# Attention's 66 turns written out in place of a loop: constant waits, fixed addresses, no increments behind register waits

## Chip, cores and metric

The kernel runs on one core of a Trainium2 chip. The metric is device time in microseconds for one execution; before the change the median of three runs is 1326.93 us.

## What is computed

Four layers in a row, each added to its input (x is 8 x 128 x 512, fp32):

```python
x = x + _L0_cond_ref(x, ...)          # quantised 512x512 projection with a low-rank part
x = x + _L1_cond_ref(x, ...)          # projection with one of 8 adapters per batch
x = x + _L2_cond_ref(x, Wq, Wk, Wv, Wo, q_norm_w, k_norm_w, k_cache, v_cache, block_table, cache_seqlens)
x = x + _L3_cond_ref(x, W, b, coeff, mask)
```

The third is attention, and it takes most of the time:

```python
q = _rope(_rmsnorm(x @ Wq.T, q_norm_w), pos)       # 32 heads of 128
k = _rope(_rmsnorm(x @ Wk.T, k_norm_w), pos)       # 8 heads of 128
v = x @ Wv.T
k_all = concat(k_cache[block_table], k)            # 512 cached keys + 128 new
v_all = concat(v_cache[block_table], v)
scores = where(valid, q @ k_all.T / sqrt(128), -1e30)
out = (softmax(scores) @ v_all) @ Wo.T
```

## The kernel before

Attention goes over 8 groups of heads (G) times 8 batches (B), 64 steps. A step is one key head with its four query heads (R = 4), 128 queries and 640 keys. Every fp32 product is made of three fp32r matmuls over a high and a low half of each operand (`passes`). The high half is a rounded copy, mostly from ACT (`ptH`, `kH`, `qH`, `xH`, `wH`, `oH`), the low half is full minus high, from DVE (`rest`, one line of the profile, L410) or from POOL (`wL`, `vL`).

The steps are pipelined by hand over turns. Turn n scores step n (`works`), begins step n + 1 (`begins`: projections, rotary, key and query transposes), ends step n - 1 (`ends`: the transposed probabilities times the values) and puts out step n - 2 (`outs`). There are 66 turns beside a first one numbered -1. Each engine has its own program of a turn, in a fixed written order, and semaphores between them; there is no scheduler. TensorE's order in a full turn is: `score(0)`, `turn_probs` of block 1, `project_kv`, two heads of `project_out`, `score(1)`, the other two heads, `score(2)`, block 2 and `times_values(0)`, `score(3)`, `project_q`, block 3, `times_values(1)`, block 4, `times_values(2)`, `turn_new_keys`, `times_values(3)`, `turn_queries`, `times_values(4)`, and block 0 of the step just scored.

What the other engines do in the places that matter here:

- DVE: `masked_max(h)` (L430, then the bias, L436, from two small SBUF tiles) for each head; `q_w`, `q_w`, `q_u` (L475, L477, L479) from the projected queries; then the low halves of blocks 3 and 4, of the cached keys (`kL` from `k_raw` and `kH`), the new keys and the queries (`qL`).
- ACT: the exponential of each head (L341), the high halves, `qH` (L385).
- POOL: `vH`, `vL`, the new key's rotary and norm (ending in `k_rot`, L291), `normalise(0)`, `normalise(1)` (L258), the low half of a slice of weights (`wL`, L300), `normalise(2)`, the sum `q_u` (L305), `normalise(3)`, then `q_mean` and `q_inv` (L311, L313).

Turns -1, 0, 1 and 62 to 65 are written out; turns 2 to 61 are 30 passes of a loop of two turns. Inside the loop the turn's number is a register, so semaphore values and the moving addresses (weights, rotary rows, x) are registers too. A wait through `hold` on POOL, ACT and DVE is there followed by an increment of a semaphore that nobody waits for. SP has a loop of four turns of its own that copies the pages.

Of the kernel before, what the change touches and what calls it, by code (L numbers as in the profile page):

```python
# [18 lines left out]
R = 4  # L19
# [6 lines left out]
JT = KEYS // P  # L26
# [63 lines left out]
def attention(nc, acc, xTs, qA, qB, kA, kB, ident, key_no, late_from, pages, wH, wL, wr, wall, kv_cache,  # L90
# [8 lines left out]
    with ctx:  # L99
# [73 lines left out]
        act_passed, pool_passed, dve_passed = sem("act_passed"), sem("pool_passed"), sem("dve_passed")  # L173
# [28 lines left out]
        @block.sync  # L202
        def _(sp):
            copy_pages = page_copier(nc, sp, pages, kv_cache, gathered, pages_copied)

            def load_pages(m, p, slot, times):

                wait(sp, cache_lo, m - 1)
                wait(sp, v_lo, m - 1)
                sp.wait_ge(pages_copied[slot], 16 * NPAGE * times)  # L210
                sp.dma_start(k_raw[p][:, :].rearrange("d (j s) -> d j s", j=NPAGE),
                             gathered[slot, 0, :].rearrange("(j d s) -> d j s", j=NPAGE, d=P)).then_inc(kv_in[p], 16)
                sp.dma_start(v_raw[p][:, :, :],
                             gathered[slot, 1, :].rearrange("(t k d) -> k t d", t=KT, k=P)).then_inc(kv_in[p], 16)

            def load_weights(m):


                wait(sp, w_lo, m - LEAD)
                sp.dma_start(wr[:, :], wall[bass.ds(m, 1), :, :].rearrange("o p n -> (o p) n")  # L220
                             ).then_inc(w_in, 16)

            def turn(i, r):
                n = i * RING + r
                copy_pages(n + 3, (r + 3) % RING)
                load_pages(n + 2, r % 2, (r + 2) % RING, i + (r + 2) // RING + 1)
                sp.wait_ge(kv_in[r % 2], 32 * (i * (RING // 2) + r // 2 + 1))
                load_weights(n + LEAD + 1)

            load_pages(0, 0, 0, 1)  # L230
            load_pages(1, 1, 1, 1)
            load_weights(LEAD)
            turn(0, 0)
            with sp.Fori(0, (STEPS - 4) // RING) as i:
                for r in range(1, RING + 1):
                    turn(i, r)
            load_pages(STEPS - 1, 1, (STEPS - 1) % RING, STEPS // RING)
            for p in range(2):
                sp.wait_ge(kv_in[p], 32 * STEPS // 2)

        @block.gpsimd
        def _(pool):
# [8 lines left out]
            def turn(n, p, outs, ends, works, begins):  # L251
# [3 lines left out]
                def normalise(h):  # L255

                    hold(pool, pool_passed, inv_ok, n * R + h + 1)
                    done = Gp.tensor_scalar(prob[p][:, h, :], prob[p][:, h, :], den_inv[p][:, h:h + 1], 1.0,  # L258
                                            ALU.mult, ALU.mult)
                    if h == R - 1:  # L260
                        done.then_inc(normed, 1)

                if works:

                    if outs:
                        hold(pool, pool_passed, pv_done, (n - 1) * JT)
                    hold(pool, pool_passed, kv_in[p], 32 * (n // 2 + 1))
                    rounded(vH[p][:, KT, :], kv[p][:, 1, :]).then_inc(v_hi, 1)
                    rounded(vH[p][:, 0:KT, :], v_raw[p][:, :, :]).then_inc(v_hi, 1)
                    hold(pool, pool_passed, v_hi, (n + 1) * 2)  # L270
                    Gp.tensor_tensor(vL[p][:, KT, :], kv[p][:, 1, :], vH[p][:, KT, :].bitcast(FP32), ALU.subtract)
                    Gp.tensor_tensor(vL[p][:, 0:KT, :], v_raw[p][:, :, :], vH[p][:, 0:KT, :].bitcast(FP32),
                                     ALU.subtract).then_inc(v_lo, 1)
                if begins:
# [4 lines left out]
                    hold(pool, pool_passed, k_sq, m + 1)  # L279
                    Gp.tensor_scalar(k_mean[:, :], k_sum[:, :], 1.0 / P, EPS, ALU.mult, ALU.add).then_inc(k_mean_ok, 1)  # L280
                    hold(pool, pool_passed, k_turned, m)
# [3 lines left out]
                    hold(pool, pool_passed, k_mean_ok, m + 1)  # L285
                    Gp.tensor_tensor(k_inv[:, :], k_mean[:, :], halves[:, 0:1], ALU.pow).then_inc(k_inv_ok, 1)
                    hold(pool, pool_passed, k_parts, (m + 1) * 3)
                    Gp.tensor_tensor(k_u[:, :], k_u[:, :], k_w[:, :], ALU.add).then_inc(k_added, 1)
                    hold(pool, pool_passed, k_added, m + 1)
                    hold(pool, pool_passed, k_inv_ok, m + 1)  # L290
                    Gp.tensor_scalar(k_rot[:, :], k_u[:, :], k_inv[:, 0:1], 1.0, ALU.mult, ALU.mult  # L291
                                     ).then_inc(k_ready, 1)
                if works:
                    normalise(0)
                    normalise(1)

                    if not isinstance(n, int) or n < STEPS - 2:
                        at = bass.ds(((n + LEAD) % (2 * CHUNKS)) * CHUNK, CHUNK)
                        hold(pool, pool_passed, w_hi, n + 1)
# [8 lines left out]
                if begins:  # L308

                    hold(pool, pool_passed, sums_ok, m + 1)  # L310
                    Gp.tensor_scalar(q_mean[:, :], q_sums[:, :], 1.0, P * EPS, ALU.mult, ALU.add).then_inc(q_mean_ok, 1)  # L311
                    hold(pool, pool_passed, q_mean_ok, m + 1)
                    Gp.tensor_tensor(q_inv[q][:, :], q_mean[:, :], halves[:, :], ALU.pow).then_inc(q_inv_ok, 1)  # L313

            steps(pool, turn)

        @block.scalar
        def _(act):
            A = nc.scalar
            def place_row(m, parity):  # L320


                hold(act, act_passed, q_done, m - 1)
                A.copy(xH[parity][:, :, :], xTs[:, :, bass.ds((m % B) * P, P)]).then_inc(x_hi, 1)

            def turn(n, p, outs, ends, works, begins):
# [18 lines left out]
                if begins and (not isinstance(m, int) or m + 1 < STEPS):  # L345
                    place_row(m + 1, p)
# [14 lines left out]
                if works:  # L361
                    soft(1)
                    if not isinstance(n, int) or n < STEPS - 2:

                        at = bass.ds(((n + LEAD) % (2 * CHUNKS)) * CHUNK, CHUNK)
                        hold(act, act_passed, w_in, 16 * (n + 1))
# [10 lines left out]
                if begins:  # L377

                    hold(act, act_passed, kv_in[q], 32 * (m // 2 + 1))
# [22 lines left out]
            steps(act, turn)  # L402

        @block.vector
        def _(dve):
# [11 lines left out]
            def turn(n, p, outs, ends, works, begins):  # L417
# [8 lines left out]
                def masked_max(h):  # L426

                    s = scores[h % 2][:, :, 0:HALF]
                    hold(dve, dve_passed, scored, n * R + h + 1)
# [3 lines left out]
                    if h == 0:  # L433
                        hold(dve, dve_passed, q_inv_ok, n + 1)
# [8 lines left out]
                if works:  # L443
                    hold(dve, dve_passed, late_ok, n + 1)
                    masked_max(0)
                if begins and (not isinstance(m, int) or m + 1 < STEPS):
# [56 lines left out]
            steps(dve, turn)  # L503

        @block.tensor
        def _(pe):
            def turn(n, p, outs, ends, works, begins):
# [3 lines left out]
                def score(h):  # L511
# [6 lines left out]
                    if not (isinstance(n, int) and n == 0 and h < 2):  # L518
# [116 lines left out]
            steps(pe, turn)  # L635
# [796 lines left out]
```

## Time and profile before

| | us |
|---|---|
| median of 3 runs | 1326.93 |
| lowest and highest of them | 1326.3, 1327.28 |
| the profiled execution | 1329.55 |
| its span, first to last instruction | 1327.7 |
| TensorE matmuls busy | 1238.0 (93%) |
| DVE, POOL, ACT busy | 989.0, 923.2, 782.4 |

TensorE's mean granted clock over the span is 0.992. The profile names engines PE (TensorE matmuls), PEld (its weight loads), DVE, ACT, POOL and SP; Lnn is a line of the kernel. Busy times of matmuls overlap a little, since their ends are modelled; what counts is when each one starts.

### The profile page before, as it was taken

To read this page: it belongs to the slowest core of one execution; us is meant where nothing else is said; L and a number is where in the kernel's file an instruction comes from. 1 tells how busy PE (TensorE), PEld (TensorE's weight loads), DVE (VectorE), ACT (ScalarE), POOL (GpSimd) and SP (SyncE) were. 2 spreads that over 40 slices of the span, in tenths; PEclk is the share of its full clock that TensorE was granted. 3 is DMA by queue.
4 is the path that set the end of the run, shared out by engine and by line. 5 is a ranking of instruction groups with operands and counts; after the bars stand their busy time and mean duration, and the time that the engine had idled before them with its cause. 6 is when DMAs were issued, how large, how long until landed. Compare 5 with 4: busy or idle time off the path is not lost. (4 is left out here: it accounts for less than half of the span.)

```text
span 1327.7 us, 31091 instructions
## 1 busy us (share of the span) xinstructions
PE 1238.0 (93%) x6992; PEld 1042.9 (79%) x6992; DVE 989.0 (74%) x2202; ACT 782.4 (59%) x1624; POOL 923.2 (70%) x1289
## 2 busy tenths in 40 slices
PE   2199789999999999999999999999999999999978
PEld 0178678888888888888888888888888888888757
DVE  7557477787778777877787778777877787778733
ACT  3133456666666666666666666666666666666544
POOL 5775377777777777777777777777777777777511
PEclk9999899999999999999999999999999999999999
DMA  4031323333333232333333333323333333332035
GB/s 172 22 103 54 81 71 84 81 82 80 82 81 81 70 77 75 82 81 82 81 82 80 82 81 81 75 72 78 80 82 80 82 81 82 80 82 55 0 129 197
DMA packets 235048, 108.99 MB, mean 82 GB/s; under 512 B 152593, under 2 KB 218386, under 8 KB 234770
## 3 DMA queue, kind: packets, MB, share of 16 engines
q1 hardware_dynamic: 235026, 108.73, 32.0%
q8 instruction: 9, 0.15, 0.1%
q14 instruction: 13, 0.11, 0.0%
HBM read 106.55 MB, written 35.65 MB: 107 GB/s over the span
## 5 line engine op out<-in xcount | busy, mean ns | idle before, releaser
L341 ACT ACTIVATE prob<-scores,bias,q_inv 128x640 f32<-128x640 f32 x256 | 226.7, 886 | 319.7 <-DVE bias L436 319.7
L410 DVE TENSOR_TENSOR ptL<-turned,ptH 128x512 fp32r<-128x512 f32 x320 | 217.0, 687 | 91.5 <-ACT ptH L334 88.6
L258 POOL TENSOR_SCALAR prob<-prob,den_inv 128x640 f32<-128x640 f32 x256 | 231.9, 906 | 39.8 <-DVE den_inv L441 39.8
L430 DVE CUSTOM_DVE_ANT_0 scores<-scores,late 128x640 f32<-128x640 f32 x256 | 211.8, 828 | 53.5 <-PE scores L60 44.6
L536 PE MATMUL turned<-ident,prob 128*128 128x128 f32 x1280 | 195.8, 276 | 0.3 <-DVE ptL L410 0.2
L536 PEld LDWEIGHTS turned<-ident,prob 128*128 128x128 f32 x1280 | 155.0, 141 | 40.5 <-issue 21.7
L334 ACT CAST ptH<-turned 128x512 fp32r<-128x512 f32 x320 | 176.2, 583 | 15.7 <-PE turned L536 15.7
L60 PE MATMUL p_q<-wH,xH 128*128 (+1 forms) x512 | 178.6, 349 | 2.8 <-DVE xL L410 2.3
L60 PE MATMUL p_q<-wH,xL 128*128 (+1 forms) x512 | 173.7, 339 | 0.0
L60 PE MATMUL p_q<-wL,xH 128*128 (+1 forms) x512 | 173.7, 339 | 0.0
L60 PE MATMUL scores<-kH,qH 128*128 128x320 f32 x512 | 165.0, 322 | 4.5 <-ACT prob L341 2.0
L60 PE MATMUL p_o<-ptH,vH 128*128 128x512 f32 x320 | 154.2, 482 | 6.3 <-DVE ptL L410 2.3
L60 PE MATMUL scores<-kH,qL 128*128 128x320 f32 x512 | 158.7, 310 | 0.0
L60 PE MATMUL scores<-kL,qH 128*128 128x320 f32 x512 | 158.7, 310 | 0.0
L305 POOL TENSOR_TENSOR q_u<-q_u,q_w 128x512 f32<-128x512 f32 x64 | 83.4, 1304 | 65.8 <-DVE q_u L479 65.8
L60 PE MATMUL p_o<-ptL,vH 128*128 128x512 f32 x320 | 126.7, 396 | 0.0
L60 PE MATMUL p_o<-ptH,vL 128*128 128x512 f32 x320 | 126.1, 394 | 0.0
L60 PEld LDWEIGHTS scores<-kH,qH 128*128 128x128 f32 x512 | 96.7, 189 | 23.3 <-issue 8.3
L60 PEld LDWEIGHTS p_q<-wH,xH 128*128 128x128 f32 x512 | 98.1, 192 | 11.6 <-DVE xL L410 2.5
L60 PEld LDWEIGHTS p_q<-wL,xH 128*128 128x128 f32 x512 | 97.8, 191 | 10.5
L60 PEld LDWEIGHTS p_q<-wH,xL 128*128 128x128 f32 x512 | 98.0, 191 | 7.9
L60 PEld LDWEIGHTS scores<-kH,qL 128*128 128x128 f32 x512 | 96.9, 189 | 8.1
(213 smaller groups left out, 2906.1 us busy)
## 6 DMA issues: line engine op xcount, KB each, us to landing
gathered<-in_kv_cache SPq DMA_DIRECT2D x1024, 32.0 KB, 2.1
wr<-in_wall SPq DMA_DIRECT2D x71, 320.0 KB, 3.1
k_raw<-gathered SPq DMA_DIRECT2D x64, 256.0 KB, 3.6
v_raw<-gathered SPq DMA_DIRECT2D x64, 256.0 KB, 3.9
raw_mask<-in_mask SPq DMA_DIRECT2D x8, 1024.0 KB, 5.5
acc<-in_x SPq DMA_DIRECT2D x1, 2048.0 KB, 10.5
xTs<-in_xT SPq DMA_DIRECT2D x1, 2048.0 KB, 14.9
out<-y SPq DMA_DIRECT2D x8, 256.0 KB, 2.2
```

Of the source, the lines that this page charges most:

```text
L60: return nc.tensor.matmul(o, l, r, start=start, stop=stop)
L258: done = Gp.tensor_scalar(prob[p][:, h, :], prob[p][:, h, :], den_inv[p][:, h:h + 1], 1.0, ALU.mult, ALU.mult)
L305: Gp.tensor_tensor(q_u[:, :, :], q_u[:, :, :], q_w[:, :, :], ALU.add).then_inc(q_ready, 1)
L334: A.copy(ptH[j % 3][:, :], turned[BANK[j]][:, :]).then_inc(pt_hi, 1)
L341: A.activation(prob[p][:, h, :].rearrange("p (a k) -> p a k", a=2), scores[h % 2][:, :, 0:HALF], ACT.Exp, bias=bias[p][:, h:h + 1], scale= ...
L410: return V.tensor_tensor(o, full, high.bitcast(FP32), ALU.subtract)
L430: V.tensor_tensor_reduce(out=s, in0=s, in1=late[:, :, :], scale=1.0, scalar=LOWEST, op0=ALU.subtract, op1=ALU.max, accum_out=row_max[:, h: ...
L536: last = nc.tensor.transpose(turned[BANK[j]][:, h * P:(h + 1) * P], prob[buffer][:, h, j * P:(j + 1) * P], ident[:, :])
```

## The change

`steps` becomes a Python loop that writes out every turn with n as a plain number, on TensorE, DVE, ACT and POOL; SP's loop is written out too. Semaphore values and addresses are then constants. `hold` becomes `wait`, so the increments behind the waits go, and with them three semaphores.

```diff
-        def hold(engine, passed, semaphore, value):
-
-
-            if isinstance(value, int):
-                wait(engine, semaphore, value)
-                return
-            engine.wait_ge(semaphore, value)
-            engine.sem_inc(passed, 1)
-
-        def steps(engine, turn):
-
-            turn(-1, 1, False, False, False, True)
-            turn(0, 0, False, False, True, True)
-            turn(1, 1, False, True, True, True)
-            with engine.Fori(1, STEPS // 2 - 1) as i:
-                turn(i * 2, 0, True, True, True, True)
-                turn(i * 2 + 1, 1, True, True, True, True)
-            turn(STEPS - 2, 0, True, True, True, True)
-            turn(STEPS - 1, 1, True, True, True, False)
-            turn(STEPS, 0, True, True, False, False)
-            turn(STEPS + 1, 1, True, False, False, False)
+        def steps(turn):
+
+            for n in range(-1, STEPS + 2):
+                turn(n, n % 2, n >= 2, 1 <= n <= STEPS, 0 <= n < STEPS, n + 1 < STEPS)
...
-            with sp.Fori(0, (STEPS - 4) // RING) as i:
-                for r in range(1, RING + 1):
-                    turn(i, r)
+            for n in range(1, STEPS - 3):
+                turn(n // RING, n % RING)
...
-                    hold(pool, pool_passed, inv_ok, n * R + h + 1)
+                    wait(pool, inv_ok, n * R + h + 1)
...
-                    hold(pool, pool_passed, q_parts, m + 1)
+                    wait(pool, q_parts, m + 1)
```

All other `hold` calls change in the same way (14 places on POOL, 17 waits a turn; 3 on ACT, 3 on DVE). The order of the work on an engine stays. Two places of the built programs show it; the names in a row are the tile written and the tiles read.

POOL, second turn of the loop, from `normalise(1)` to `q_inv`, before: rows of line 184 are the registers of the waits' values (increments of a semaphore alone are not listed).

```order
L258 TENSOR_SCALAR prob<-prob,den_inv 128x640 [waits inv_ok]
L300 ISA [waits w_hi]
L300 TENSOR_TENSOR wL<-wr,wH 128x640
L184 REGISTER_ALU
L258 TENSOR_SCALAR prob<-prob,den_inv 128x640 [waits inv_ok]
L305 TENSOR_TENSOR q_u<-q_u,q_w 128x512 [waits q_parts]
L184 REGISTER_ALU
L258 TENSOR_SCALAR prob<-prob,den_inv 128x640 [waits inv_ok]
L311 TENSOR_SCALAR q_mean<-q_sums 128x4 [waits sums_ok]
L313 TENSOR_TENSOR q_inv<-q_mean,halves 128x4 [waits q_mean_ok]
```

The same place of a turn after the change, `normalise(0)` included in the first row's x2:

```order
L239 TENSOR_SCALAR prob<-prob,den_inv 128x640 [waits inv_ok] x2
L281 TENSOR_TENSOR wL<-wr,wH 128x640 [waits w_hi]
L239 TENSOR_SCALAR prob<-prob,den_inv 128x640 [waits inv_ok]
L286 TENSOR_TENSOR q_u<-q_u,q_w 128x512 [waits q_parts]
L239 TENSOR_SCALAR prob<-prob,den_inv 128x640 [waits inv_ok]
L292 TENSOR_SCALAR q_mean<-q_sums 128x4 [waits sums_ok]
L294 TENSOR_TENSOR q_inv<-q_mean,halves 128x4 [waits q_mean_ok]
```

Nothing has moved past anything; the register rows are gone, and the wait for `w_hi` sits on the work itself.

DVE, second turn of the loop, from the third block's reciprocal to `q_u`, before:

```order
L441 RECIPROCAL den_inv<-den 128x1 [waits exp_done]
L184 REGISTER_ALU
L430 ISA scores,row_max<-scores,late 128x2x320 [waits scored]
L430 ISA row_max 128x1
L436 SCALAR_TENSOR_TENSOR bias<-row_max,q_inv 128x1 [waits row_max_ok]
L475 REGISTER_ALU [waits q_turned,q_done]
L475 TENSOR_TENSOR q_w<-p_q,qB 128x4x64
L477 ISA
L477 TENSOR_TENSOR q_w<-p_q,qB 128x4x64
L479 REGISTER_ALU
L479 TENSOR_TENSOR q_u<-p_q,qA 128x512
```

After:

```order
L422 RECIPROCAL den_inv<-den 128x1 [waits exp_done]
L411 ISA scores,row_max<-scores,late 128x2x320 [waits scored]
L411 ISA row_max 128x1
L417 SCALAR_TENSOR_TENSOR bias<-row_max,q_inv 128x1 [waits row_max_ok]
L456 TENSOR_TENSOR q_w<-p_q,qB 128x4x64 [waits q_turned,q_done]
L458 TENSOR_TENSOR q_w<-p_q,qB 128x4x64
L460 TENSOR_TENSOR q_u<-p_q,qA 128x512
```

Again the order is the same and the rows for addresses and waits between the work are gone. TensorE's program, listed in the same way, grows from 1034 rows to 6062 (DVE from 384 to 2146, ACT from 236 to 1179, POOL from 221 to 1234, SP from 355 to 2351).

## Rows read from the trace of the kernel before

**Rows 1.** Windows view, 208 to 1226 us: busy us (x instructions), clock, DMA
```profile
core 0: us, PE busy (x) PEld busy (x) DVE busy (x) ACT busy (x) POOL busy (x), PEclk, DMA share, GB/s
208.00:1226.00 1018.00, 1013.08 (x5882) 861.49 (x5881) 806.38 (x1883) 655.30 (x1412) 761.46 (x1119) 1.00 0.33 79
```
**Rows 2.** Tile view of q_u on POOL, 220 to 1226 us: durations, first and last start
```profile
L305 POOL TENSOR_TENSOR q_u<-q_u,q_w x58: 1284/1293/1298, 222.2 to 1209.6; 128x512 f32<-128x512 f32 x58
```
**Rows 3.** Waits of PEld, 208 to 1226 us: total, times, longest
```profile
PEld turned L536 <- issue: 20.7, 58, 0.4
PEld p_o L60 <- DVE ptL L410: 19.1, 58, 0.5
```
**Rows 4.** Timeline of PE, two loop turns: start, duration, line, operation
```profile
566.80 0.60 PE L536 MATMUL turned<-ident,prob 128*128 128x128 f32 x4
...
569.07 0.27 PE L586 MATMUL scores<-ident,k_rot 128*128 128x128 f32 x1
569.15 0.50 PE L60 MATMUL p_o<-ptH,vH 128*128 128x512 f32 x1
...
571.28 0.65 PE L536 MATMUL turned<-ident,prob 128*128 128x128 f32 x4
571.98 0.41 PE L60 MATMUL scores<-kH,qH 128*128 128x320 f32 x1
...
584.13 0.60 PE L536 MATMUL turned<-ident,prob 128*128 128x128 f32 x4
...
589.28 0.41 PE L60 MATMUL scores<-kH,qH 128*128 128x320 f32 x1
```
**Rows 5.** Timeline of PE, end of turn 62, written out before too
```profile
1241.95 0.60 PE L536 MATMUL turned<-ident,prob 128*128 128x128 f32 x4
...
1244.22 0.27 PE L586 MATMUL scores<-ident,k_rot 128*128 128x128 f32 x1
1244.45 0.50 PE L60 MATMUL p_o<-ptH,vH 128*128 128x512 f32 x1
...
1245.25 0.60 PE L595 MATMUL turned<-ident,q_u 128*128 128x128 f32 x4
...
1246.85 0.42 PE L60 MATMUL scores<-kH,qH 128*128 128x320 f32 x1
```
**Rows 6.** Timelines of DVE and POOL in a loop turn, by start
```profile
567.76 0.68 DVE L479 TENSOR_TENSOR q_u<-p_q,qA 128x512 f32<-128x512 f32 x1
568.63 1.29 POOL L305 TENSOR_TENSOR q_u<-q_u,q_w 128x512 f32<-128x512 f32 x1 [1.13 <-DVE q_u L479]
569.89 1.26 POOL L258 TENSOR_SCALAR prob<-prob,den_inv 128x640 f32<-128x640 f32 x1
```
**Rows 7.** The same of DVE and POOL in turn 62
```profile
1242.82 0.68 DVE L479 TENSOR_TENSOR q_u<-p_q,qA 128x512 f32<-128x512 f32 x1
1243.58 1.29 POOL L305 TENSOR_TENSOR q_u<-q_u,q_w 128x512 f32<-128x512 f32 x1 [1.49 <-DVE q_u L479]
1244.85 0.80 POOL L258 TENSOR_SCALAR prob<-prob,den_inv 128x640 f32<-128x640 f32 x1
```
**Rows 8.** Timelines of POOL and DVE in loop turns: normalise and bias that meet
```profile
563.30 0.80 POOL L258 TENSOR_SCALAR prob<-prob,den_inv 128x640 f32<-128x640 f32 x1
563.31 0.18 DVE L436 SCALAR_TENSOR_TENSOR bias<-row_max,q_inv 128x1 f32<-128x1 f32 x1
...
580.45 0.80 POOL L258 TENSOR_SCALAR prob<-prob,den_inv 128x640 f32<-128x640 f32 x1
580.64 0.62 DVE L436 SCALAR_TENSOR_TENSOR bias<-row_max,q_inv 128x1 f32<-128x1 f32 x1
...
584.36 0.16 DVE L436 SCALAR_TENSOR_TENSOR bias<-row_max,q_inv 128x1 f32<-128x1 f32 x1
584.45 0.80 POOL L258 TENSOR_SCALAR prob<-prob,den_inv 128x640 f32<-128x640 f32 x1
```
**Rows 9.** DMA queue of instructions: packets, MB, share; whole run, 165 to 205 us
```profile
q8 instruction: 9, 0.15, 0.1%
...
q8 instruction: 2, 0.03, 0.4%
```

More of the change, by code:

```diff
@@ L278, in turn @@
                     b_ = kB[:, row, :].rearrange("p o d -> p (o d)")
-                    hold(pool, pool_passed, k_sq, m + 1)
+                    wait(pool, k_sq, m + 1)
                     Gp.tensor_scalar(k_mean[:, :], k_sum[:, :], 1.0 / P, EPS, ALU.mult, ALU.add).then_inc(k_mean_ok, 1)
-                    hold(pool, pool_passed, k_turned, m)
+                    wait(pool, k_turned, m)
                     Gp.tensor_tensor(k_u[:, :], kv[q][:, 0, :], a, ALU.mult).then_inc(k_parts, 1)
@@ L295, in turn @@
                     normalise(1)
-                    if not isinstance(n, int) or n < STEPS - 2:
+                    if n < STEPS - 2:
                         at = bass.ds(((n + LEAD) % (2 * CHUNKS)) * CHUNK, CHUNK)
-                        hold(pool, pool_passed, w_hi, n + 1)
+                        wait(pool, w_hi, n + 1)
                         Gp.tensor_tensor(wL[:, at], wr[:, :], wH[:, at].bitcast(FP32), ALU.subtract).then_inc(w_lo, 1)
@@ L308, in turn @@
                 if begins:
-                    hold(pool, pool_passed, sums_ok, m + 1)
+                    wait(pool, sums_ok, m + 1)
                     Gp.tensor_scalar(q_mean[:, :], q_sums[:, :], 1.0, P * EPS, ALU.mult, ALU.add).then_inc(q_mean_ok, 1)
-                    hold(pool, pool_passed, q_mean_ok, m + 1)
+                    wait(pool, q_mean_ok, m + 1)
                     Gp.tensor_tensor(q_inv[q][:, :], q_mean[:, :], halves[:, :], ALU.pow).then_inc(q_inv_ok, 1)
-            steps(pool, turn)
+            steps(turn)
         @block.scalar
@@ L320, in place_row @@
             def place_row(m, parity):
-                hold(act, act_passed, q_done, m - 1)
+                wait(act, q_done, m - 1)
                 A.copy(xH[parity][:, :, :], xTs[:, :, bass.ds((m % B) * P, P)]).then_inc(x_hi, 1)
@@ L343, in soft @@
                                  accum_out=den[p][:, h:h + 1]).then_inc(exp_done, 1)
-                if begins and (not isinstance(m, int) or m + 1 < STEPS):
+                if begins and m + 1 < STEPS:
                     place_row(m + 1, p)
@@ L362, in turn @@
                     soft(1)
-                    if not isinstance(n, int) or n < STEPS - 2:
+                    if n < STEPS - 2:
                         at = bass.ds(((n + LEAD) % (2 * CHUNKS)) * CHUNK, CHUNK)
-                        hold(act, act_passed, w_in, 16 * (n + 1))
+                        wait(act, w_in, 16 * (n + 1))
                         A.copy(wH[:, at], wr[:, :]).then_inc(w_hi, 1)
@@ L377, in turn @@
                 if begins:
-                    hold(act, act_passed, kv_in[q], 32 * (m // 2 + 1))
+                    wait(act, kv_in[q], 32 * (m // 2 + 1))
                     wait(act, scored, m * R)
@@ L401, in _ @@
             A.activation(table_out[:, :], ident[:, 0:1], ACT.Exp).then_inc(table_in, 1)
-            steps(act, turn)
+            steps(turn)
         @block.vector
@@ L428, in masked_max @@
                     s = scores[h % 2][:, :, 0:HALF]
-                    hold(dve, dve_passed, scored, n * R + h + 1)
+                    wait(dve, scored, n * R + h + 1)
                     V.tensor_tensor_reduce(out=s, in0=s, in1=late[:, :, :], scale=1.0, scalar=LOWEST,
@@ L433, in masked_max @@
                     if h == 0:
-                        hold(dve, dve_passed, q_inv_ok, n + 1)
+                        wait(dve, q_inv_ok, n + 1)
                     dve.wait_ge(row_max_ok, n * R + h + 1)
@@ L443, in turn @@
                 if works:
-                    hold(dve, dve_passed, late_ok, n + 1)
+                    wait(dve, late_ok, n + 1)
                     masked_max(0)
-                if begins and (not isinstance(m, int) or m + 1 < STEPS):
+                if begins and m + 1 < STEPS:
                     low_row(m + 1, p)
@@ L502, in _ @@
             low_row(0, 0)
-            steps(dve, turn)
+            steps(turn)
         @block.tensor
@@ L517, in score @@
                         pe.wait_ge(q_lo, n + 1)
-                    if not (isinstance(n, int) and n == 0 and h < 2):
+                    if n * R + h >= 2:
                         pe.wait_ge(exp_done, n * R + h - 1)
@@ L633, in turn @@
                     turn_probs(n, p, 0)
-            steps(pe, turn)
+            steps(turn)
 def last_layer(nc, acc, ident, coeffs, minus_one, mask, wH, wL, bias3, out):
```

15 lines of the change are left out of this document (7 added, 8 removed).

## Prediction

> **What bounds the kernel now.** I read the windows first, then the repeat time of one instruction, then the order in time of TensorE, and only then the two engines that feed it. In the 1018 us from 208 to 1226 us, where the loop runs, TensorE's matmuls are busy 1013.08 us at the full granted clock, and no other engine is near that [rows 1]. So attention is bound by TensorE, and the only time to be had is what TensorE loses between its matmuls. POOL's rotary add of the queries comes back 57 times between 222.2 and 1209.6 us [rows 2]: (1209.6 - 222.2) / 57 = 17.32 us a turn. The list of waits shows that TensorE's weight loads idle at few places: 19.1 us for DVE's low half of a probability block and 20.7 us put down to "issue", 58 times each [rows 3].
>
> The order in time says where these places are [rows 4]. I cut a turn in two. The **body** goes from the first score matmul to the transposes of probability block 3: 571.98 to 584.13 = 12.15 us, back to back. The **tail** goes from those transposes to the next turn's first score matmul: 566.80 to 571.98 = 5.18 us in the turn that crosses the loop's back edge, 584.13 to 589.28 = 5.15 us in the other. The losses sit in the tail. It holds a circle: the query projection ends, DVE forms q_w and q_u, POOL adds them, TensorE transposes the queries; POOL normalises the last head, TensorE transposes block 0. POOL's last normalise starts at 569.89 and takes 1.26 us [rows 6], so it ends at 571.15, and the transposes start at 571.28 [rows 4]: the wait called "issue" is for POOL.
>
> **What a turn written out looks like** can be read in this very trace, since turn 62 is written out with constants even before [rows 5]. From its block 3 (1241.95) to the score matmul of turn 63 (1246.85) are 4.90 us, 0.25 to 0.28 less than in the loop. This is my nearest row for the whole change.
>
> **The change part by part.**
>
> 1. The increments behind register waits. In the loop DVE's q_u starts at 567.76, takes 0.68, and POOL starts its add at 568.63: 0.19 us after its end. In turn 62 the same hop is 1242.82 + 0.68 = 1243.50 to 1243.58: 0.08 us [rows 6, 7]. So an increment that stands between a wait and the work costs 0.11 us where the wait is what the engine is at. POOL has 17 of them a turn, but only those on the circle count: the one ahead of q_u directly, and those ahead of q_mean, q_inv and the key's k_rot, which bring the first head's bias and the normalise of head 0 earlier.
>
> 2. A collision goes the other way. POOL's last normalise takes 1.26 us in the loop and 0.80 in turn 62 [rows 6, 7]. In the loop DVE's low half of the cached keys (two SBUF inputs) gets in first and POOL is held; with POOL's add 0.11 us earlier the normalise gets in first, and DVE is held. TensorE needs the normalise sooner than the low keys, so this is worth 0.46 us on that branch, and the wait called "issue" goes. What is late next is the chain from the query transposes over ACT's qH and DVE's first qL to the scores: 1245.25 to 1246.85 = 1.60 us [rows 5]. I take this as the floor of the tail's second half.
>
> 3. The tail's first half, block 3 to query transposes, is 1241.95 to 1245.25 = 3.30 us in turn 62. It holds one wait: 1244.22 to 1244.45 is 0.23 us between the new key's transpose and the next matmul, against 569.07 to 569.15 = 0.08 where nothing waits [rows 4, 5]. So 0.15 us is waiting, for the low half of block 3. That block hangs on the bias of head 3, and this on the bias of head 2, which took 0.62 us where 0.16 is its own time, because normalise of head 0 had started at 580.45, 0.19 us before it [rows 8]. In a steady written-out state the key's chain on POOL is about 0.2 us shorter (two hops of item 1), so head 0 is in front in every turn and its end, which releases the bias, comes about 0.12 us earlier than in turn 62, whose own start still followed a loop turn (about one hop: my estimate). That leaves 0.03 of the 0.15 us.
>
> 4. Register arithmetic and the back edge. TensorE's own register rows stand between matmuls that run back to back (the body is 12.15 us whatever the turn). The back edge shows as the 0.03 us by which one tail is longer than the other. I give them nothing beyond items 1 to 3. SP's copies are the same transfers in the same order; its registers go, its waits stay: nothing.
>
> The sum: a written-out turn is 12.15 + (3.30 - 0.12) + 1.60 = 16.93 us, against 17.32, so 0.39 us. The loop holds 60 turns (2 to 61): 23.4 us. The profiled execution took 1329.55 us with a span of 1327.7, so 1306.2 for it, and 1326.93 - 23.4 = 1303.5 for the median. Some turns will not run so clean (rival A below happening here and there), and I forecast 1305.
>
> Bounds: if every turn is only as good as turn 62, the turn is 12.15 + 4.90 = 17.05 and the gain 0.27 x 60 = 16 us (1311). If the score matmul could follow at once, the tail loses another 0.1 us a turn and the 0.03: 1296. So 1297 to 1312 is the likeliest case's own range.
>
> **Rivals.**
>
> A. *The bias of head 3 is held by the normalise of head 2* (slower). In the loop this bias starts at 584.36 and the normalise at 584.45, the bias 0.09 us in front, and it takes 0.16 us [rows 8]. The normalise of head 2 stands behind POOL's low weights and the normalise of head 1, which itself waits for DVE over one of the hops that item 1 shortens by 0.11 us. So after the change the normalise starts 0.02 us ahead of the bias. Which of them is held then? The row at 563.31 is the nearest: the bias started 0.01 us after the normalise (563.30) and was done in 0.18; at 0.19 us behind it took 0.62 [rows 8]. The turning point is somewhere between 0.01 and 0.19 us, and 0.02 lies beside the end that is not held. Held, the bias would end some 0.6 us late; exponential, high and low half of block 3 follow one another without slack, so TensorE would wait 0.6 us more a turn: 16.93 + 0.6 = 17.53 against 17.32, 0.21 x 60 = 13 us slower, 1340. It takes the gain away entirely once 0.39 / 0.6 = two turns in three are held. The Trainium skill, "SBUF — State Buffer", section "Who interferes with whom", says that a DVE instruction with two SBUF inputs and a GpSimd instruction that reads SBUF exclude each other, and that the one that starts first keeps the port for its whole duration. By that rule alone the 0.02 us decides against the bias, and the kernel gets slower. The trace agrees at 0.19 us and not at 0.01. Chance: 0.14 that most turns are held, 0.12 that a part is (1312 to 1326).
>
> B. *Code arrives late* (slower). TensorE's rows in the program grow from 1034 to 6062. The queue that brings instructions in the larger blocks moved 9 of them in the whole run [rows 9]; in proportion there would be 9 x 6062 / 1034 = 53, 44 more. The two that came between 165 and 205 us took 0.4% of 16 engines' 40 us [rows 9], 1.28 us each. All of it exposed would be 56 us (1305 + 56 = 1361); from 23 / 44 = 0.53 us a block on it eats the gain. Against it: both blocks came while turns 0 and 1 ran, code that is written out already, and what TensorE idled there had other causes by name; a block has more than a turn of 17 us to arrive in. The Trainium skill, "Runtime: NRT & Kernel Launch", section "Instruction fetch mechanics", says that the sequencer fetches the next block while it executes the present one, and that it is a branch out of the loaded code that stalls; rows 9 fit that. Chance 0.04.
>
> C. *Nothing comes of it*: the gaps close on POOL and DVE, and another wait of the tail takes them up at once, as in the pair of loop turns, where one has its loss at the low half of block 3 and the other at the last normalise, and both are 17.32. Against it stands turn 62, which has both shortened. It would give 1325 to 1329. Chance 0.04.
>
> **How the numbers follow.** The clean case has 0.66, the partly held one 0.12, A 0.14, B 0.04, C 0.04. 0.2% of 1327 us is 2.7 us, about what a measurement of this kernel tells from no change. Faster are the clean and the partly held case, less a sliver: 0.77; within 0.2%: 0.05; slower: 0.18. The range goes from 1297 to 1326, which leaves out A, B and most of C.
>
> **What would show it.** The repeat of POOL's query add falls to 16.9 to 17.0 us; the hop from q_u's end to POOL is 0.08 in all turns; the last normalise takes 0.80 and the cached keys' low half about 1.25; "issue" disappears from TensorE's waits and the score matmul waits for qL. The bias of head 2 is near 0.5 to 0.6 us everywhere, the bias of head 3 0.16 to 0.19. It is wrong if the bias of head 3 shows 0.8 us, if TensorE idles at moments when an instruction block lands, or if the tail keeps a wait for the low half of block 3 of more than 0.15 us.

## The result and the profile after

The changed kernel takes 1318.53 us (median of 5 runs, 1314.81 to 1319.43), the kernel before 1327.19 us beside it (5 runs, 1326.3 to 1327.9). The ratio is 0.9931 with a 95% interval of 0.9916 to 0.9945, so 8.7 us or 0.7% faster. I had forecast 1305 us with a range of 1297 to 1326: the sign and the range hold, but of the 22 us forecast only 8.7 came. The profiled execution took 1318.59 us with a span of 1316.6. Its counterpart of before lay 2.4 us above the median of its kernel, so between the two profiles the difference is 11.0 us; the sums below are made against that.

The windows view over the stretch in which the turns 2 to 61 run (the columns are those of [rows 1]):

```profile
208.00:1215.00 1007.00, 1003.89 (x5882) 868.84 (x5880) 823.21 (x1882) 657.50 (x1411) 752.24 (x1119) 1.00 0.34 81
```

The same 5882 matmuls are done in 1007 us where they took 1018 [rows 1], at the same full clock. TensorE is still the bound. The repeat of POOL's query add:

```profile
L286 POOL TENSOR_TENSOR q_u<-q_u,q_w x59: 1270/1292/1301, 222.5 to 1216.2; 128x512 f32<-128x512 f32 x59
```

(1216.2 - 222.5) / 58 = 17.13 us a turn, against 17.32 [rows 2] and the 16.93 that I had forecast. The waits of TensorE's weight loads, 208 to 1215 us (total, times, longest), are down to one:

```profile
PEld p_o L60 <- DVE ptL L391: 23.1, 58, 1.0
```

"Issue" is gone, as forecast, but the wait for the low half of a probability block has not shrunk (19.1 us in [rows 3]), and its longest is now 1.0 us. Where it sits is seen in TensorE's timeline (start, duration, line, operation), one tail and the body behind it:

```profile
597.87 0.60 PE L517 MATMUL turned<-ident,prob 128*128 128x128 f32 x4
...
600.14 0.27 PE L567 MATMUL scores<-ident,k_rot 128*128 128x128 f32 x1
600.40 0.50 PE L60 MATMUL p_o<-ptH,vH 128*128 128x512 f32 x1
...
601.20 0.60 PE L576 MATMUL turned<-ident,q_u 128*128 128x128 f32 x4
...
602.80 0.41 PE L60 MATMUL scores<-kH,qH 128*128 128x320 f32 x1
...
614.96 0.60 PE L517 MATMUL turned<-ident,prob 128*128 128x128 f32 x4
```

Body: 602.80 to 614.96 = 12.16 us, unchanged. Tail: 597.87 to 602.80 = 4.93 us, of which the second half (query transposes to scores) is the 1.60 of [rows 5]. The first half is 3.33, and in it stands a gap of 600.14 to 600.40 = 0.26 us, where the prediction wanted 0.08 plus 0.03. So of the wait of [rows 5] nothing has gone. The timelines of DVE and POOL over the same turn, by start, show both what came true and what did not:

```profile
598.74 0.68 DVE L460 TENSOR_TENSOR q_u<-p_q,qA 128x512 f32<-128x512 f32 x1
599.51 1.30 POOL L286 TENSOR_TENSOR q_u<-q_u,q_w 128x512 f32<-128x512 f32 x1 [0.77 <-DVE q_u L460]
600.78 0.81 POOL L239 TENSOR_SCALAR prob<-prob,den_inv 128x640 f32<-128x640 f32 x1
600.87 1.25 DVE L391 TENSOR_TENSOR kL<-k_raw,kH 128x512 fp32r<-128x512 f32 x1
...
605.40 0.68 DVE L391 TENSOR_TENSOR xL<-xTs,xH 128x512 fp32r<-128x512 f32 x1
605.44 1.12 POOL L230 TENSOR_SCALAR vH<-v_raw 128x512 fp32r<-128x512 f32 x1
608.44 0.19 POOL L261 TENSOR_SCALAR k_mean<-k_sum 128x1 f32<-128x1 f32 x1
611.13 0.80 POOL L239 TENSOR_SCALAR prob<-prob,den_inv 128x640 f32<-128x640 f32 x1
611.31 0.62 DVE L417 SCALAR_TENSOR_TENSOR bias<-row_max,q_inv 128x1 f32<-128x1 f32 x1
...
615.02 0.80 POOL L239 TENSOR_SCALAR prob<-prob,den_inv 128x640 f32<-128x640 f32 x1
615.04 0.16 DVE L417 SCALAR_TENSOR_TENSOR bias<-row_max,q_inv 128x1 f32<-128x1 f32 x1
```

The hop from q_u to POOL is 599.51 - (598.74 + 0.68) = 0.09 us, the last normalise takes 0.81 and the cached keys' low half 1.25: items 1 and 2 as written. The bias of head 2 (611.31) starts 0.18 us behind the normalise of head 0, takes 0.62, and so ends 9.13 us after the turn's first score matmul; in turn 62 of before it was 9.10 (1229.82 to 1238.92), so the 0.12 us that the prediction wanted have not come. The bias of head 3 starts 0.02 us behind the normalise of head 2, just as rival A worked out, and is mostly free at 0.16. In 5 of the 60 turns it is not; one of them:

```profile
408.78 0.81 POOL L239 TENSOR_SCALAR prob<-prob,den_inv 128x640 f32<-128x640 f32 x1
408.80 0.79 DVE L417 SCALAR_TENSOR_TENSOR bias<-row_max,q_inv 128x1 f32<-128x1 f32 x1
```

Turn by turn, 55 take 17.08 us and these 5 take 17.69. So the profiles balance: forecast 0.39 x 60 = 23.4; less 0.15 x 60 = 9 for the wait that stayed (17.08 against 16.93); less 5 x 0.61 = 3 for the held turns; leaves 11.4, and 11.1 is what the spans differ by. What this balance can't tell is which part of the change earned the rest. The queue that brings instructions in the larger blocks, whole run (packets, MB, share):

```profile
q8 instruction: 55, 0.90, 0.3%
```

I had counted 53 of the larger blocks and 55 came (and 76 of the smaller), and TensorE has no wait but the one above: rival B is out.

### The profile page after: what moved, and what is told of

The parts are those of the page before. It is cut to its first block and busy times, and to the rows that moved or that the text cites. A ratio compares the mean times of both kernels' runs of the same rounds, so it can differ in the third digit from the quotient of the medians.

```text
span 1316.6 us, 24545 instructions
## 1 busy us (share of the span) xinstructions
PE 1228.8 (93%) x6992; PEld 1051.0 (80%) x6992; DVE 1005.8 (76%) x2202; ACT 784.8 (60%) x1624; POOL 913.9 (69%) x1289
## 5 line engine op out<-in xcount | busy, mean ns | idle before, releaser
L239 POOL TENSOR_SCALAR prob<-prob,den_inv 128x640 f32<-128x640 f32 x256 | 205.1, 801 | 52.5 <-DVE den_inv L422 52.5
L517 PE MATMUL turned<-ident,prob 128*128 128x128 f32 x1280 | 192.2, 273 | 0.3 <-DVE ptL L391 0.2
L517 PEld LDWEIGHTS turned<-ident,prob 128*128 128x128 f32 x1280 | 159.7, 141 | 27.3 <-DVE ptL L391 0.6
L60 PE MATMUL p_q<-wH,xH 128*128 128x256 f32 (+1 forms) x512 | 178.7, 349 | 2.8 <-DVE xL L391 2.3
L60 PE MATMUL p_q<-wH,xL 128*128 128x256 f32 (+1 forms) x512 | 173.5, 339 | 0.0
L60 PE MATMUL p_q<-wL,xH 128*128 128x256 f32 (+1 forms) x512 | 173.0, 338 | 0.0
L292 POOL TENSOR_SCALAR q_mean<-q_sums 128x4 f32<-128x4 f32 x64 | 12.3, 193 | 148.4 <-DVE q_sums L477 148.4
```

The lines of the kernel that those rows point to most:

```text
L60: return nc.tensor.matmul(o, l, r, start=start, stop=stop)
L517: last = nc.tensor.transpose(turned[BANK[j]][:, h * P:(h + 1) * P], prob[buffer][:, h, j * P:(j + 1) * P], ident[:, :])
```

## The experiments

Parts 2 and 3 start from the loop of the kernel before, all others from the changed kernel. Each time is the median of 4 or 5 runs, beside 9 runs of the kernel before on the same chip (median 1327.79 or 1327.8 us; 1328.68 us for the loop of four, the run with one increment on DVE, and the one with three on POOL), and the ratios are to those. Beside the changed kernel the one before took 1327.19 us, so a difference from 1318.53 us can be off by the 0.6 to 1.5 us between these medians.

**1. Written out, but with the increments back.** My theory said that the increments carry the whole gain and the loop's registers none; the rival said that it is the other way round.

```diff
+        def hold(engine, passed, semaphore, value):
+
+            if value <= 0:
+                return
+            engine.wait_ge(semaphore, value)
+            engine.sem_inc(passed, 1)
...
-                    wait(pool, inv_ok, n * R + h + 1)
+                    hold(pool, pool_passed, inv_ok, n * R + h + 1)
```

All 20 places change like the last one.

> The changed kernel, with every wait that was a hold in the loop followed by an increment again (20 places), now in all 66 turns; numbers, addresses and order stay constants. Theory 1, the increments behind the waits are what the gain came from: the hop from DVE's q_u to POOL's add is 0.19 us again, the turn 17.25 to 17.35 us, the time 1324 to 1328. Theory 2, it came from registers and the back edge (DVE's register row ahead of q_w, TensorE's rows): the hop is 0.19 but the turn stays at 17.1, the time 1317 to 1320. If both have a part, about 1322.

Measured: 1308.89 us (1307.64 to 1310.19), ratio 0.9856 (0.9841 to 0.9871). This lies below what either theory allowed. With every increment back the kernel is 9.6 us faster than without them, and 19 us faster than the loop that has them too. TensorE's timeline of one tail of this kernel:

```profile
576.43 0.60 PE L525 MATMUL turned<-ident,prob 128*128 128x128 f32 x4
...
578.70 0.27 PE L575 MATMUL scores<-ident,k_rot 128*128 128x128 f32 x1
578.72 0.48 PE L60 MATMUL p_o<-ptH,vH 128*128 128x512 f32 x1
...
579.52 0.66 PE L584 MATMUL turned<-ident,q_u 128*128 128x128 f32 x4
...
580.84 0.66 PE L525 MATMUL turned<-ident,prob 128*128 128x128 f32 x4
...
581.25 0.40 PE L60 MATMUL scores<-kH,qH 128*128 128x320 f32 x1
```

The gap ahead of p_o is 0.02 us: no wait for the low half of block 3, first half 3.09 us. The second half is 1.73, since the hop to POOL and the late normalise are back. Sum 4.82 against 4.93. DVE in that tail, then DVE and POOL in the turn behind it:

```profile
576.63 0.42 DVE L464 TENSOR_TENSOR q_w<-p_q,qB 128x256 f32<-128x256 f32 x1 [0.22 <-PE p_q L60]
...
589.90 0.18 DVE L425 SCALAR_TENSOR_TENSOR bias<-row_max,q_inv 128x1 f32<-128x1 f32 x1
...
590.06 1.71 POOL L247 TENSOR_SCALAR prob<-prob,den_inv 128x640 f32<-128x640 f32 x2
```

With POOL's chain slower by its increments the normalise of head 0 starts 0.16 us *behind* the bias of head 2, and the bias takes 0.18 instead of 0.62. That is what the missing increments lost. What the loop costs shows in two places. q_w starts 576.63 - 576.43 = 0.20 us after the transposes of block 3; in the loop of before it is 0.29, from 566.80 [rows 4] to 567.09. And the scores follow block 0's transposes by 581.25 - 580.84 = 0.41 us, where behind the back edge it is 571.98 - 571.28 = 0.70 [rows 4].

**2. The loop, without twelve of its increments.** The other corner of the square, or near it: only the increments go (at seven of POOL's waits, three of ACT's, two of DVE's), and registers and back edge stay.

```diff
+        def bare(engine, passed, semaphore, value):
+
+            wait(engine, semaphore, value) if isinstance(value, int) else engine.wait_ge(semaphore, value)
...
-                    hold(pool, pool_passed, v_hi, (n + 1) * 2)
+                    bare(pool, pool_passed, v_hi, (n + 1) * 2)
```

> The kernel before, loop and registers kept, with 12 of the 20 increments taken away (those of q_u's add, q_inv, the key's parts, vL, the weights, DVE's late_ok and q_inv_ok, ACT's three); those ahead of normalise, k_rot, q_mean, k_mean, vH and of DVE's maximum stay. Theory 1, increments: q_u's hop is 0.08 us, and the time falls to 1315 to 1320 although the loop is kept; the bias of head 3 is never held, since the increment ahead of normalise(1) stays. Theory 2, registers and back edge: 1325 to 1328.

Measured: 1334.0 us (1333.61 to 1337.22), ratio 1.0056 (1.0043 to 1.007): slower than the loop with all of them, and slower than either theory allowed. Two turns in a row, POOL's normalise of head 0 and DVE's bias of head 2:

```profile
564.65 0.80 POOL L262 TENSOR_SCALAR prob<-prob,den_inv 128x640 f32<-128x640 f32 x1
...
582.11 0.80 POOL L262 TENSOR_SCALAR prob<-prob,den_inv 128x640 f32<-128x640 f32 x1
```
```profile
564.78 0.68 DVE L440 SCALAR_TENSOR_TENSOR bias<-row_max,q_inv 128x1 f32<-128x1 f32 x1
...
582.25 0.67 DVE L440 SCALAR_TENSOR_TENSOR bias<-row_max,q_inv 128x1 f32<-128x1 f32 x1
```

Both are held, at 0.13 and 0.14 us behind. In the loop of before only one in two was: 563.31 took 0.18 and 580.64 took 0.62 [rows 8]. So the four corners are:

| | increments | without (loop: without 12) |
|---|---|---|
| loop | 1327.8 | 1334.0 |
| written out | 1308.9 | 1318.5 |

Writing out gives 15 to 19 us, and taking the increments away *costs* 6 to 10. The change did both. The corner at the upper right is not exact, as 8 of the 20 increments are still in it.

**3. A loop of four turns in place of two.** Half the back edges, all registers and increments kept.

```diff
+            with engine.Fori(0, STEPS // 4 - 1) as i:
+                for r in range(2, 6):
+                    turn(i * 4 + r, r % 2, True, True, True, True)
```

> The kernel before, increments and registers kept, with four turns in a pass of the loop in place of two: 15 back edges in place of 30. The unrolled kernel with all increments is 19 us faster than the kernel before; what of that is the back edge? Theory 1, the back edge: the scores start 0.70 us after block 0's transposes behind one, 0.50 us elsewhere, 0.41 us unrolled, and each long tail also leaves POOL early against the bias of head 2, which is then held in the next turn. Half the edges save 15 x 0.2 = 3 us directly and up to 15 x 0.37 = 6 us with the holds: 1320 to 1325. Theory 2, only registers count: 1326 to 1329.

Measured: 1321.82 us (1321.06 to 1323.73), ratio 0.995 (0.9937 to 0.9964), 6.9 us less than the loop of two. TensorE's weight loads still wait at the scores for "issue", half as often: from 208 to 1200 us they did so 29 times in the kernel before (8.1 us) and 14 times in the loop of four (4.1 us). The turns of a pass take 17.06, 17.06, 17.41 and 17.34 us; the bias of head 2 is held only in the turn behind the back edge. So one back edge costs about 6.9 / 15 = 0.46 us, partly itself and partly by what it does to the order of POOL and DVE in the turn after it. The prediction had read it as 0.03 us. The registers are the smaller part: two turns of a pass have neither a back edge nor a held bias, and take 17.06 us where most turns of part 1, with the same increments, take 16.95. That is 0.11 us, about the 0.09 by which q_w starts earlier in part 1.

**4. Is the bias of head 2 what the missing increments cost?** Two of them are put back, ahead of the new key's k_rot and nowhere else.

```diff
                    wait(pool, k_added, m + 1)
+                    pool.sem_inc(pool_passed, 1)
                    wait(pool, k_inv_ok, m + 1)
+                    pool.sem_inc(pool_passed, 1)
```

> The changed kernel with two increments a turn given back, both on POOL ahead of k_rot. Why was the kernel with all increments 10 us faster than without? Theory: only because POOL then reaches normalise(0) after DVE's bias of head 2 has read its tiles. Two increments move normalise(0) by 0.2 us, from 0.17 us ahead of that bias to about level with it: the bias takes 0.2 us in place of 0.62 in most turns, TensorE's wait for the low half of block 3 goes, the turn is 16.9 to 17.0 us and the time 1308 to 1312. Rival: the gain was made by other increments (DVE's, ACT's, or those of vH and the weights): 1317 to 1320.

Measured: 1302.46 us (1300.63 to 1303.48), ratio 0.9809 (0.9796 to 0.9823): 16 us below the changed kernel and below the range expected, for two instructions that do nothing. Tile view of the bias on DVE, 226 to 1196 us (min/median/max in ns), and POOL's query add:

```profile
L420 DVE SCALAR_TENSOR_TENSOR bias<-row_max,q_inv x232: 159/164/207, 226.0 to 1195.6; 128x1 f32<-128x1 f32 x116
```
```profile
L289 POOL TENSOR_TENSOR q_u<-q_u,q_w x60: 1287/1294/1300, 220.4 to 1214.5; 128x512 f32<-128x512 f32 x60
```

The longest of these biases is 0.207 us: none is held, of head 2 or of head 3. The turn is (1214.5 - 220.4) / 59 = 16.85 us. Against 17.08 that makes 0.23 x 60 = 14 us, and the five held turns that are gone make 3. Its tail on TensorE:

```profile
572.60 0.60 PE L520 MATMUL turned<-ident,prob 128*128 128x128 f32 x4
...
574.86 0.27 PE L570 MATMUL scores<-ident,k_rot 128*128 128x128 f32 x1
574.89 0.48 PE L60 MATMUL p_o<-ptH,vH 128*128 128x512 f32 x1
...
575.67 0.60 PE L579 MATMUL turned<-ident,q_u 128*128 128x128 f32 x4
...
577.30 0.41 PE L60 MATMUL scores<-kH,qH 128*128 128x320 f32 x1
```

First half 3.07, second 1.63, tail 4.70 us. Against the changed kernel's 4.93 all of the difference is the wait for block 3's low half.

**5. The same by order instead of by delay.** The normalise of head 0 is done ahead of the key's k_inv, well before the bias of head 2.

```diff
+                    if works:
+                        normalise(0)
                     wait(pool, k_mean_ok, m + 1)
                     Gp.tensor_tensor(k_inv[:, :], k_mean[:, :], halves[:, 0:1], ALU.pow).then_inc(k_inv_ok, 1)
```

> The changed kernel with normalise(0) on POOL ahead of k_inv, k_u's sum and k_rot in place of behind them (all else as it is). Theory: TensorE's wait for the low half of block 3 (0.18 us a turn) comes from the bias of head 2 being held to the end of normalise(0); with it over sooner the bias of head 2 is held 0.2 us or not at all, the wait goes, the turn is 16.90 to 16.95 us, and the time 1307 to 1312 (some turns with the bias of head 3 held remain). Rival: block 3 is late for another reason (ACT's order, the transposes): 1317 to 1320. Second rival: k_rot comes late and the key's transposes wait for it: over 1325.

Measured: 1300.76 us (1300.02 to 1302.5), ratio 0.98 (0.9786 to 0.9813), below the range expected: the bias is not held less, but not at all. POOL's normalise and DVE's bias in one turn:

```profile
567.68 0.80 POOL L239 TENSOR_SCALAR prob<-prob,den_inv 128x640 f32<-128x640 f32 x1
```
```profile
569.26 0.19 DVE L420 SCALAR_TENSOR_TENSOR bias<-row_max,q_inv 128x1 f32<-128x1 f32 x1
```

The normalise is over 0.78 us before the bias starts. Delay and order agree to 2 us, so what cost time was that the two meet, not where POOL's work stands.

**6. Why the key's chain was not early enough.** The prediction wanted normalise(0) early enough to let the bias go 0.12 us sooner. Here DVE's low half of the next x, which meets POOL's vH in the changed kernel, is cut to two columns (so most of that half is left out of the computation).

```diff
-                rest(xL[parity][:, :, :], xTs[:, :, bass.ds((m % B) * P, P)], xH[parity][:, :, :]).then_inc(x_lo, 1)
+                if m < 2:
+                    rest(xL[parity][:, :, :], xTs[:, :, bass.ds((m % B) * P, P)], xH[parity][:, :, :]
+                         ).then_inc(x_lo, 1)
+                else:
+                    rest(xL[parity][:, 0, 0:2], xTs[:, 0, bass.ds((m % B) * P, 2)], xH[parity][:, 0, 0:2]
+                         ).then_inc(x_lo, 1)
```

> The changed kernel, but the low half of x (xL, DVE) is computed in full only for steps 0 and 1; from step 2 on it covers 2 of 512 columns, so the projections use stale low halves. Theory: xL now starts 0.04 us ahead of POOL's vH of the cached values and holds it 0.5 us; without it vH takes 0.62 us, k_mean follows its own input (ACT's sum) and normalise(0) comes 0.14 us earlier, the bias of head 2 ends 0.14 us earlier, and TensorE's wait for block 3 shrinks from 0.18 to 0.04 us: turn 16.92 to 16.97, time 1309 to 1313. Rival: POOL's delay is hidden behind ACT anyway: 1317 to 1320.

Measured: 1313.43 us (1312.98 to 1314.54), ratio 0.989 (0.9875 to 0.9905), at the upper end of the range expected. DVE and POOL, by start:

```profile
569.05 0.15 DVE L391 TENSOR_TENSOR xL<-xTs,xH 128x2 fp32r<-128x2 f32 x1
569.09 0.62 POOL L230 TENSOR_SCALAR vH<-v_raw 128x512 fp32r<-128x512 f32 x1
571.96 0.19 POOL L261 TENSOR_SCALAR k_mean<-k_sum 128x1 f32<-128x1 f32 x1 [0.45 <-ACT k_w L341]
574.65 0.80 POOL L239 TENSOR_SCALAR prob<-prob,den_inv 128x640 f32<-128x640 f32 x1
574.96 0.49 DVE L422 SCALAR_TENSOR_TENSOR bias<-row_max,q_inv 128x1 f32<-128x1 f32 x1
```

vH takes 0.62 instead of the 1.12 at 605.44 above, k_mean waits for ACT as it did in the loop, normalise(0) starts 0.31 us ahead of the bias instead of 0.18, and the bias is held 0.49 in place of 0.62. Turns without another hold take 16.95 us, all but the forecast 16.93. So the collision of xL and vH is what ate item 3. But 12 turns now have the bias of head 3 held and take 17.6 us, which gives most of it back.

**7. The bias of head 3.** One increment ahead of the normalise of head 1 shifts that of head 2 to behind the bias:

```diff
                     wait(pool, inv_ok, n * R + h + 1)
+                    if h == 1:
+                        pool.sem_inc(pool_passed, 1)
```

> The changed kernel with one increment a turn given back, on POOL ahead of normalise(1), so that normalise(2) starts 0.05 to 0.1 us later against the bias of head 3. If the 5 turns in which that bias took 0.79 us are a race with normalise(2): no such turn is left, all turns take 17.08 us, and the time falls by 5 x 0.61 = 3 us, to 1315 to 1316, with less spread between runs. If the held turns have another cause, or if the increment costs what it does on the circle: 1318 to 1325.

Measured: 1314.41 us (1312.85 to 1315.64), ratio 0.9896 (0.9881 to 0.9912). No bias of head 3 starts behind that normalise any more and none of them takes 0.79 us (one, which starts 0.37 us ahead of it, takes 0.41), and about 4 us are gone (1318.53 - 1314.41), against the 3 us priced for five held turns. The opposite, to make DVE late there by a reciprocal of its own:

```diff
+                    if h == R - 1:
+                        V.reciprocal(unused[:, :], den[p][:, 2:3])
                     dve.wait_ge(row_max_ok, n * R + h + 1)
```

> The changed kernel with one extra DVE reciprocal of a 128x1 tile ahead of the bias of head 3 (some 0.07 us), so that this bias starts 0.09 to 0.1 us behind normalise(2) in place of 0.02 to 0.04. If starting behind is what gets it held: it is held in every turn (0.73 us), each turn costs 0.6 us more, 17.7 us, and the time is 1348 to 1354. If the turning point lies beyond 0.1 us: 1317 to 1322, the extra 0.07 us hidden or not.

Measured: 1314.35 us (1313.32 to 1315.2), ratio 0.99 (0.9885 to 0.9915). This run tells nothing of what it was made for: the reciprocal was done while DVE waited anyhow, the bias still started 19 to 39 ns behind, and no turn was held. So I put one increment on DVE between the wait and the bias, where nothing hides it:

```diff
                     dve.wait_ge(row_max_ok, n * R + h + 1)
+                    if h == R - 1:
+                        dve.sem_inc(dve_passed, 1)
```

> The changed kernel with one increment a turn on DVE between the wait of the bias of head 3 and the bias. It starts about 0.1 us later, 0.12 to 0.13 us behind normalise(2); the extra reciprocal of the earlier run did not move it at all. Theory (starting far enough behind normalise gets the bias held): held in every turn, some 0.7 us each, turn 17.6 to 17.75 us, time 1346 to 1354, slower than the kernel before. Rival (the few held turns are chance): 1315 to 1322, bias of head 3 at 0.16 to 0.2 us.

Measured: 1352.9 us (1349.88 to 1355.02), ratio 1.0186 (1.0172 to 1.02). One increment, 34 us. POOL's normalise of head 2 and DVE's bias of head 3:

```profile
573.83 0.80 POOL L240 TENSOR_SCALAR prob<-prob,den_inv 128x640 f32<-128x640 f32 x1
```
```profile
573.97 0.66 DVE L420 SCALAR_TENSOR_TENSOR bias<-row_max,q_inv 128x1 f32<-128x1 f32 x1 [0.16 <-DVE row_max L412]
```

0.14 us behind, the bias is held in all 60 turns, and each takes 17.7 us; TensorE's wait for the low half of block 3 grows from 22.7 to 54.1 us (208 to 1200 us): the mechanism and the 0.6 us of rival A, in full.

**8. Together.** The reordered normalise(0) of part 5 with the increment of part 7, and the three increments of 4 and 7:

> The changed kernel with normalise(0) ahead of k_inv (as in the run of that name, 1300.8) and one increment ahead of normalise(1). If the early normalise(0) leaves turns in which the bias of head 3 is held, they go here: 1298 to 1300. Its profile showed hardly any, so 1299.5 to 1301.5 is likelier; above 1303 the increment would be on the circle.

> The changed kernel with three increments a turn given back: two ahead of k_rot (that run: 1302.5) and one ahead of normalise(1). Theory: neither bias is ever held: turn 16.86 us in all turns, 1299 to 1301, with a small spread. Rival: nothing left to gain by the third: 1302 to 1303.5.

Measured: 1300.28 us (1299.5 to 1300.91), ratio 0.9793 (0.9779 to 0.9806), and 1301.1 us (1299.09 to 1302.24), ratio 0.979 (0.9776 to 0.9803). Both lie within the spread of parts 5 and 4 alone, as those had no held bias of head 3 left to mend. In the first, TensorE's weight loads still wait for POOL's q_u ahead of the query transposes, 10.8 us from 208 to 1200 us. Its median is the lowest found, 27 us below the kernel before and 18 below the changed one, but part 5 alone can't be told from it.

## Why the prediction was right and where it failed

- **The bound, the circle, items 1 and 2 as mechanisms: right.** Body 12.16 us unchanged; hop 0.09; last normalise 0.81; cached keys' low half 1.25; "issue" gone; second half of the tail 1.60. The Trainium skill, "SBUF — State Buffer", section "Who interferes with whom", says that of a GpSimd instruction that reads SBUF and a DVE one with two SBUF inputs the first to issue keeps the port for its whole length. By the recorded starts the trace agrees where DVE starts 0.08 us or more behind (0.62 to 0.68 us for the bias at 0.13 to 0.19 us, 1.25 for the cached keys' low half at 0.09), and for most turns not at 0.02.
- **Item 3, "that leaves 0.03 of the 0.15 us": this term failed, and it is worth 9 of the missing us.** The 0.12 us that I took off rested on a key chain on POOL that starts one hop earlier than in turn 62. Its length is what it was there:

```profile
1235.42 0.19 POOL L280 TENSOR_SCALAR k_mean<-k_sum 128x1 f32<-128x1 f32 x1 [0.44 <-ACT k_w L360]
...
1238.12 0.80 POOL L258 TENSOR_SCALAR prob<-prob,den_inv 128x640 f32<-128x640 f32 x1
```

  From k_mean to normalise(0) these are 2.70 us, and in the changed kernel 611.13 - 608.44 = 2.69. What failed is the start. DVE's xL now gets in 0.04 us ahead of POOL's vH, which takes 1.12 us in place of 0.62, and k_mean follows POOL's own work instead of ACT. In the loop it was the other way round: vH started 0.2 us ahead, took 0.62, and xL took 0.96. The wait that stays is 0.26 - 0.08 = 0.18 us, more than the 0.15 that I had named as a sign of being wrong. I had looked for meetings of POOL and DVE in the tail alone; this one is in the body, where TensorE loses nothing at the time. And my nearest row could not show it: turn 62 has no xL, since there is no further step to prepare. The changed kernel's own turn 62, which has none either, does what item 3 says:

```profile
1225.04 0.19 POOL L261 TENSOR_SCALAR k_mean<-k_sum 128x1 f32<-128x1 f32 x1 [0.45 <-ACT k_w L341]
...
1227.72 0.80 POOL L239 TENSOR_SCALAR prob<-prob,den_inv 128x640 f32<-128x640 f32 x1
1228.05 0.48 DVE L417 SCALAR_TENSOR_TENSOR bias<-row_max,q_inv 128x1 f32<-128x1 f32 x1
...
1233.95 0.27 PE L567 MATMUL scores<-ident,k_rot 128*128 128x128 f32 x1
1234.06 0.50 PE L60 MATMUL p_o<-ptH,vH 128*128 128x512 f32 x1
```

  The bias starts 0.33 us behind normalise(0) and takes 0.48, and the gap is 0.11 us, the forecast 0.08 plus 0.03. Part 6 takes the collision away in all turns and finds 16.95 us.
- **More than its size was off.** I asked how much earlier the hold on the bias of head 2 would end, and not whether it has to happen. In the loop it happens in one turn of two [rows 8]; in the changed kernel in all. Held or free is worth 17.08 against 16.85 us a turn (part 4), more than half of the whole forecast gain.
- **Item 4, "I give them nothing": wrong, and so is the credit of item 1.** Registers and back edge cost 15 to 19 us (parts 1 and 2), and the increments cost nothing on balance; taking them away made the kernel slower. The proof that I gave, "one tail is longer than the other by 0.03 us", compared two tails of which the short one ([rows 4], 584.13 to 589.28) contained the wait for the low half of block 3 and the long one the back edge: two different losses of one size. And turn 62 had lost its increments, its registers and its back edge at once (beside xL, and POOL's slice of low weights), so it could not tell which of them had paid. That the kernel got faster was forecast, but the gain comes from what I had put at nothing.
- **Rival A: in part.** Its place, its 0.02 us and its 0.6 us were right, and at 0.02 the bias is mostly free. The 5 turns held cost 3 us. I had this partial case in the account with 1312 to 1326, as a less likely one. That the time fell there is luck, since most of the shortfall is item 3's and not the held turns'.
- **Rival B: out**, with 55 blocks and no stall. The Trainium skill, "Runtime: NRT & Kernel Launch", section "Instruction fetch mechanics", lets the sequencer load ahead in straight code; this trace agrees, with 55 and 76 packets and no wait of TensorE that falls to them. **Rival C: out**; 11 us came.

## What to carry to other kernels

Where two engines share a port, ask of every pair of instructions that come within a few tenths of a microsecond of each other which starts first after the change, over the whole turn and not only where the bound engine waits: making one side faster can turn a free pair into a held one, and here two idle increments more were worth 16 us. A stretch that differs from the loop in three things at once (here the written-out turn) shows what all three are worth together; run one corner of the square before you give the credit to one of them. And once the order of such a pair is known to matter, fix it by the order of the work, not by a delay: moving one normalise gained as much as the increments did and leaves 0.78 us of room.

## What the chip showed that I had not expected

- One increment between a wait and the work, in a place that nothing hides, costs little by itself (0.10 to 0.12 us), yet moved the whole kernel by 34 us upward on DVE (part 7) and two of them by 16 us downward on POOL (part 4).
- The bias of head 3 starts 16 to 38 ns behind POOL's normalise in every turn of the changed kernel, and takes 0.16 us in 55 and 0.79 in 5 of them. The held ones start 16 to 18 ns behind, the free ones 18 to 38. In part 6 the 12 held ones start 30 to 41 ns behind and the free ones 21 to 44, and with the reciprocal of part 7 all 60 are free at 19 to 39. With the roles exchanged it is otherwise: POOL's vH starts 0.03 to 0.04 us behind DVE's xL in the changed kernel's turns 2 to 61, and takes 1.12 or 1.13 us in every one. So close together the order of the starts does not decide alone; what does stays open. That the spread of the changed kernel's runs (1314.81 to 1319.43 us, wider than the 1326.3 to 1327.9 of before) comes from the number of such turns would fit 0.61 us for each, but was not shown.
- A back edge of the loop costs TensorE about 0.27 us between block 0's transposes and the scores: in the loop of four turns this stretch is mostly 0.70 us at the edge and 0.43 at the end of the two turns of a pass that have neither the edge nor a held bias. With its effect on the turn behind it, it costs 0.46.
